# Four heads in a tile, in halves: rotary queries and keys of six windowed attention layers

## The edit

A tile now holds four heads as two halves: 32 features of each head on the 128 partitions, the first and the second half side by side. The two projections of a tile give its two halves, and the weights with exchanged halves go. VectorE multiplies both halves by cosine and then by sine tables in one instruction each; GpSimd adds the products with the halves' order reversed. The scales are no longer an operand of VectorE: GpSimd multiplies them into the tables, eight times for each layer. ScalarE squares both halves, GpSimd adds the halves' squares, and TensorE sums over the 32 features of each head. A phase has four such tiles in place of eight. The scores of a head are two matmuls over 32 rows in place of one over 64; they run in two groups, with a wait between them. The query and key weights arrive in four transfers with runs of 32 numbers.

```diff
...
-    return (keep["shared_b"][:].rearrange("p (u f) -> p u f", u=2), keep["shared_a"][:].rearrange("p (u f) -> p u f", u=2),
-            keep["shared_c"])
+    return keep["shared_a"][:].rearrange("p (u k c) -> p u k c", u=2, k=4), keep["shared_c"]
...
 def load_qk(sp, io, keep, l):
-    wqk, wturn, _ = layer_weights(keep)
+    wqk, _ = layer_weights(keep)
     arrived = keep["qk_in"][l % 2]
-    sp.dma_start(keep["qkcols"][:, l % 2, :], io["qkcols"][l, :, :]).then_inc(arrived, 16)
-    sp.dma_start(wqk[:, l % 2, :], io["Wqkv2"][l, :, 0:2 * INNER]).then_inc(arrived, 16)
-    sp.dma_start(wturn[:, l % 2, :], io["turned2"][l, :, :]).then_inc(arrived, 16)
+    for role in range(2):
+        for f in range(2):
+            split = io["Wqkv2"][l, :, role * INNER:(role + 1) * INNER].rearrange("d (h f e) -> d h f e", h=HEADS, f=2)
+            sp.dma_start(wqk[:, l % 2, 2 * role + f].rearrange("p (h e) -> p h e", h=HEADS), split[:, :, f, :]).then_inc(arrived, 16)
...
     sp.dma_start(keep["edge"][:], io["edge"]).then_inc(keep["tables_in"], 16)
-    sp.dma_start(keep["pairones"][:], io["pairones"]).then_inc(keep["tables_in"], 16)
-    for k in range(4):
+    for k in (0, 2):
         sp.dma_start(keep["shared_c"][:, k, :], io["rope2"][k]).then_inc(keep["tables_in"], 16)
+        for r in range(GROUP):
+            sp.dma_start(keep["shared_c"][HALF * r:HALF * r + HALF, k + 1, :], io["rope2"][k + 1, HALF:2 * HALF, :]).then_inc(keep["tables_in"], 16)
+    for r in range(GROUP):
+        sp.dma_start(keep["qkcols"][HALF * r:HALF * r + HALF], io["qkcols"][:, 0:HALF, :].rearrange("l p k -> p l k")).then_inc(keep["tables_in"], 16)
     load_qk(sp, io, keep, 0)
...
 HEADS_AT_ONCE = HEADS // 2
-TILES = HEADS_AT_ONCE
+QUADS = HEADS_AT_ONCE // GROUP
+TILES = 2 * QUADS
 HID = 341
...
     for j, (p, k) in enumerate(ITEMS2):
+        l, s, g = PHASES[p]
+        if k == 0 and l + 1 < DEPTH:
+            steps += [("tables", l + 1, 2 * (2 * s + g) + f) for f in range(2)]
         for place in range(SLOTS):
...
-        wqk, wturn, tables = layer_weights(keep)
+        wqk, raw_tables = layer_weights(keep)
+        tables = [keep["shared_b"][:].rearrange("p (k f c) -> p k f c", k=4, f=2), sb("tables1", [P, 4, 2, CH])]
...
-        qkcols, pairones, edge, qk_in, tables_in = (keep[k] for k in ("qkcols", "pairones", "edge", "qk_in", "tables_in"))
+        qkcols, edge, qk_in, tables_in = (keep[k] for k in ("qkcols", "edge", "qk_in", "tables_in"))
+        headones = sb("headones", [P, P])
...
-        maskqb = sb("maskqb", [BQ, 1 + len(BORDERS), 4, BK], BF16)
+        maskqb = sb("maskqb", [BQ, 1 + len(BORDERS), QUADS, BK], BF16)
...
-        qk = sb("qk", [P, PHASE_BUFFERS, TILES, SPAN_MAX + WIN])
-        square = sb("square", [P, TILE_BUFFERS, SPAN_MAX + WIN])
+        qk = sb("qk", [P, PHASE_BUFFERS, TILES, 2, SPAN_MAX + WIN])
+        square = sb("square", [P, TILE_BUFFERS, 2, SPAN_MAX + WIN])
+        norm2 = sb("norm2", [P, TILE_BUFFERS, SPAN_MAX + WIN])
...
-        parts = sb("parts", [P, TILE_BUFFERS, 2, SPAN_MAX + WIN])
-        rot = sb("rot", [P, TILE_BUFFERS, SPAN_MAX + WIN])
+        parts = sb("parts", [P, TILE_BUFFERS, 2, 2, SPAN_MAX + WIN])
+        rot = sb("rot", [P, TILE_BUFFERS, 2, SPAN_MAX + WIN])
...
             return ps[:, 1, 0:w] if w > HALF_BANK else ps[:, use % 2, HALF_BANK:HALF_BANK + w]
+
+        def halves(use):
+            w = PAIR_WIDTHS[use]
+            if use < TILES:
+                return ps[:, 4 * (use % 2):4 * (use % 2) + 2, 0:w]
+            return ps[:, 0:2, 0:w] if w > HALF_BANK else ps[:, use % 2, :].rearrange("p (f c) -> p f c", f=2)[:, :, 0:w]
...
             gp.nop().then_inc(divided, 2)
+
+            def make_tables(l, m):
+
+                role, turned_part = m // 4, m // 2 % 2
+                f = m % 2
+                if m == 0:
+                    if l == 0:
+                        gp.wait_ge(tables_in, 16 * TABLE_DMAS)
+                    if l >= 2:
+                        gp.wait_ge(rescaled, TILES * 4 * (l - 1))
+                nc.gpsimd.tensor_scalar(tables[l % 2][:, 2 * role + turned_part, f, 0:XCOLS - 1], raw_tables[:, 2 * role + turned_part, 0:XCOLS - 1],
+                                        qkcols[:, l, 2 * role + f:2 * role + f + 1], -1.0 if turned_part and f else 1.0, ALU.mult, ALU.mult)\
+                    .then_inc(tables_ready, 1)
+
+            for m in range(8):
+                make_tables(0, m)
             for x in (xa[1], xb, gelu, hidden):
...
             gp.wait_ge(maskq_in, 16)
-            nc.gpsimd.tensor_copy(maskqb[:], maskq[:].unsqueeze(2).to_broadcast([BQ, 1 + len(BORDERS), 4, BK]))\
+            nc.gpsimd.tensor_copy(maskqb[:], maskq[:].unsqueeze(2).to_broadcast([BQ, 1 + len(BORDERS), QUADS, BK]))\
                 .then_inc(masks_ready, 1)
...
-                    gp.wait_ge(pair_free[n["pair"] % 2], n["pair"] // 2 + 1)
                     t = tile_no(p, i)
+                    u = t % TILE_BUFFERS
+                    gp.wait_ge(squared, t + 1)
                     if t >= TILE_BUFFERS:
                         gp.wait_ge(rescaled, t - TILE_BUFFERS + 1)
-                    nc.gpsimd.tensor_tensor(rot[:, tile_no(p, i) % TILE_BUFFERS, 0:cols], parts[:, t % TILE_BUFFERS, 0, 0:cols], parts[:, t % TILE_BUFFERS, 1, 0:cols], ALU.add)\
-                        .then_inc(added, 1)
+                    nc.gpsimd.tensor_tensor(norm2[:, u, 0:cols], square[:, u, 0, 0:cols], square[:, u, 1, 0:cols], ALU.add).then_inc(norm2_ready, 1)
+                    gp.wait_ge(pair_free[n["pair"] % 2], n["pair"] // 2 + 1)
+                    nc.gpsimd.tensor_tensor(rot[:, u, :, 0:cols], parts[:, u, 0, :, 0:cols], parts[:, u, 1, ::-1, 0:cols], ALU.add).then_inc(added, 1)
+                elif kind == "tables":
+                    make_tables(*args)
                 elif kind == "divide":
...
                     cols = tile_cols(p, i)[1]
+                    t = tile_no(p, i)
                     act.wait_ge(pair_full, n["pair"] + 1)
-                    nc.scalar.activation(square[:, tile_no(p, i) % TILE_BUFFERS, 0:cols], left(n["pair"]), ACT.Square).then_inc(squared, 1)
+                    if t >= TILE_BUFFERS:
+                        act.wait_ge(norm2_ready, t - TILE_BUFFERS + 1)
+                    nc.scalar.activation(square[:, t % TILE_BUFFERS, :, 0:cols], halves(n["pair"]), ACT.Square).then_inc(squared, 1)
                 elif kind == "squares":
...
                     use = n["pair"]
-                    f = (i % 2) * INNER + (4 * g + i // 2) * P
+                    quad = (QUADS * g + i // 2) * P
                     wait_pair_free(pe, use)
-                    for out, w in ((left, wqk), (right, wturn)):
-                        mm = nc.tensor.matmul(out(use), w[:, l % 2, f:f + P], xa[l % 2][:, c0:c0 + cols], start=True, stop=True)
+                    for f in range(2):
+                        mm = nc.tensor.matmul(halves(use)[:, f, :], wqk[:, l % 2, i % 2 * 2 + f, quad:quad + P], xa[l % 2][:, c0:c0 + cols], start=True, stop=True)
                     mm.then_inc(pair_full, 1)
...
                     cols = tile_cols(p, i)[1]
-                    pe.wait_ge(squared, tile_no(p, i) + 1)
+                    pe.wait_ge(norm2_ready, tile_no(p, i) + 1)
                     wait_free(pe, side_free, n["side"])
-                    nc.tensor.matmul(side(n["side"])[:, 0:cols], pairones[:], square[:, tile_no(p, i) % TILE_BUFFERS, 0:cols], start=True, stop=True).then_inc(side_full, 1)
+                    nc.tensor.matmul(side(n["side"])[:, 0:cols], headones[:], norm2[:, tile_no(p, i) % TILE_BUFFERS, 0:cols], start=True, stop=True).then_inc(side_full, 1)
                 elif kind == "values":
...
                         pe.wait_ge(lowered, j)
-                    banks = score_banks.rearrange("p r (h k) -> p r h k", h=4)
-                    for r in range(2):
-                        nc.tensor.matmul(banks[0:queries, r, :, 0:keys], identb2[0:queries, 0:queries],
-                                         maskqb[0:queries, mask_no(*PHASES[p][:2], k), :, 0:keys], start=True, stop=False)
-                    for c in range(4):
+                    banks = score_banks.rearrange("p r (d b k) -> p r b d k", d=QUADS, b=2)
+                    for b in range(2):
+
                         for r in range(2):
-                            rows = slice(DH * r, DH * r + DH)
-                            mm = nc.tensor.matmul(banks[0:queries, r, c, 0:keys], qk[rows, p % PHASE_BUFFERS, 2 * c, q0:q0 + queries],
-                                                  qk[rows, p % PHASE_BUFFERS, 2 * c + 1, q0:q0 + keys], start=False, stop=c == 3)
+                            nc.tensor.matmul(banks[0:queries, r, b, :, 0:keys], identb2[0:queries, 0:queries],
+                                             maskqb[0:queries, mask_no(*PHASES[p][:2], k), :, 0:keys], start=True, stop=False)
+                        if b:
+                            pe.wait_ge(half_scored, 2 * (j + 1))
```

(37 more changed lines are left out.)

## The computation

```python
DIM = 128; DEPTH = 6; HEADS = 16; DIM_HEAD = 64; WINDOW = 32; QK_SCALE = 8.0
def rotate_half(x):
    x1, x2 = jnp.split(x, 2, -1)
    return jnp.concatenate([-x2, x1], -1)
def attn_layer(x, Wqkv, qs, ksc, Wo):
    q, k, v = (sh(t) for t in jnp.split(x @ Wqkv, 3, -1))    # 16 heads of 64
    q = l2norm(q) * qs                                      # over the 64 of a head
    k = l2norm(k) * ksc
    q = q * cos * scale + rotate_half(q) * sin * scale
    k = k * cos * inv + rotate_half(k) * sin * inv
    out = local_attention(q, k, v)      # 32 keys back, softmax, weights @ v
    return out @ Wo
for i in range(DEPTH):
    x = attn_layer(shift_tokens(x), Wqkv[i], q_scale[i], k_scale[i], Wo[i]) + x
    x = ffn_layer(shift_tokens(x), ln_g[i], ln_b[i], W1[i], b1[i], W2[i], b2[i]) + x
```

## Baseline

| | |
|---|---|
| time, median of 3 executions | 1194.48 us (1191.08 to 1244.56) |
| the profiled execution's own time | 1188.36 us |
| its span on the slowest core, cores | 1186.6 us, 1182.0 to 1186.6 us |
| PE, PEld busy in the span | 975.6 us (82%), 651.9 us (55%) |
| DVE, ACT, POOL busy in the span | 815.6 us (69%), 605.1 us (51%), 445.3 us (38%) |
| granted TensorE clock, mean | 0.927 of full speed |
| granted clock, 820 to 920 us, 1020 to 1120 us, 1120 to 1187 us | 0.98, 0.85, 0.73 |

### Its profile

One profiled execution on the slowest core, in us unless ns is written; L12 is line 12 of the kernel. 1 busy time (PEld: TensorE's weight loads), 2 busy tenths in 40 slices (PEclk: granted clock), 3 DMA queues, 4 the chain that ended last, 5 costly groups with the idle time before them and its releaser, 6 DMA issues. The chain is left out here.

```text
span 1186.6 us, 17617 instructions; the slowest of 8 cores (1182.0 to 1186.6 us)
## 1 busy us (share of the span) xinstructions
PE 975.6 (82%) x5604; PEld 651.9 (55%) x5604; DVE 815.6 (69%) x1414; ACT 605.1 (51%) x1272; POOL 445.3 (38%) x454
## 2 busy tenths in 40 slices
PE   6659888988998899977888988888788888886875
PEld 2335445544554455525665866666566666664754
DVE  2756785678567857546786878787877777864672
ACT  3414344434443444435564766657676576564641
POOL 1203663366437635543341433233233232321220
PEclk9969899989998999989998999999999899997885
DMA  6174115311631253214000030003003002100000
GB/s 197 29 162 85 27 40 126 84 27 39 131 71 27 55 119 73 103 52 135 1 2 1 1 120 7 1 1 126 1 2 125 1 2 87 39 2 0 1 1 5
DMA packets 31579, 62.53 MB, mean 53 GB/s; under 512 B 7584, under 2 KB 17022, under 8 KB 27518
## 3 DMA queue, kind: packets, MB, share of 16 engines
q1 hardware_dynamic: 31488, 61.40, 19.9%
HBM read 29.79 MB, written 0.13 MB: 25 GB/s over the span
## 5 line engine op out<-in xcount | busy, mean ns | idle before, releaser
L422 ACT ACTIVATE pt<-ps 128x460 f32<-128x460 f32 (+3 forms) x256 | 129.9, 521 | 215.6 <-PE ps L555 139.4
L348 POOL TENSOR_TENSOR keysum<-pt,keysum 128x460 f32<-128x460 f32 (+3 forms) x148 | 167.4, 1131 | 117.7 <-ACT pt L422 108.1
L1094 POOL TENSOR_TENSOR rot<-parts 128x192 f32<-128x192 f32 (+6 forms) x192 | 113.4, 593 | 244.1 <-DVE qk L1360 123.3
L1351 DVE SCALAR_TENSOR_TENSOR parts<-ps,qkcols,shared_c 128x224 f32<-128x224 f32 (+12 forms) x384 | 140.5, 411 | 90.1 <-ACT square L1118 79.9
L669 DVE TENSOR_REDUCE mpart<-ps 128x1 f32<-128x1024 f32 (+3 forms) x128 | 140.1, 1117 | 86.1 <-PE ps L529 77.5
L1102 POOL TENSOR_TENSOR probs<-probs,rden_l 96x1024 f32<-96x1024 f32 (+4 forms) x50 | 86.8, 1736 | 178.0 <-DVE rden_l L1382 178.0
L1203 PE MATMUL ps<-xa,shared_b 128*128 128x224 f32 (+12 forms) x384 | 107.8, 364 | 38.8 <-DVE parts L1351 19.3
L554 PE MATMUL ps<-qx,kx 128*128 128x460 f32 (+3 forms) x256 | 116.2, 454 | 18.1 <-ACT qm L440 9.9
L573 PE MATMUL ps<-pt,vv 128*64 128x460 f32 (+3 forms) x512 | 112.5, 552 | 0.0
L529 PE MATMUL ps<-kx,qx 128*128 128x512 f32 (+3 forms) x256 | 89.5, 436 | 26.6 <-DMA km<-shared_a 9.6
L1210 PE MATMUL ps<-square,pairones 128*128 128x224 f32 (+12 forms) x384 | 101.2, 347 | 2.6 <-DVEq L1394 1.1
(11 more groups left out here) (148 smaller groups left out, 1761.2 us busy)
## 6 DMA issues: line engine op xcount, KB each, us to landing
kx<-shared_a SPq DMA_DIRECT2D x24, 256.0 KB, 3.0
kx<-shared_b SPq DMA_DIRECT2D x24, 256.0 KB, 3.4
km<-shared_a SPq DMA_DIRECT2D x24, 256.0 KB, 4.0
shared_b<-in_Wqkv SPq DMA_DIRECT2D x6, 1024.0 KB, 7.1
shared_a<-in_turned SPq DMA_DIRECT2D x6, 1024.0 KB, 9.4
qx<-shared_c SPq DMA_DIRECT2D x64, 64.0 KB, 2.8
wv_l<-in_Wqkv SPq DMA_DIRECT2D x6, 512.0 KB, 10.1
wo_l<-in_Wo SPq DMA_DIRECT2D x6, 512.0 KB, 11.3
```

What stands on the lines that cost most here:

```text
L348: nc.gpsimd.tensor_tensor(out, new, old, ALU.mult if first else ALU.add).then_inc(summed[False], 1)
L422: nc.scalar.activation(pt[:, (KB * n + kb) % PT_BUFFERS, q], score_bank(x)[:, q], ACT.Exp, scale=DH ** -0.5).then_inc(pt_ready, 1)
L1094: nc.gpsimd.tensor_tensor(rot[:, tile_no(p, i) % TILE_BUFFERS, 0:cols], parts[:, t % TILE_BUFFERS, 0, 0:cols], parts[:, t % TILE_BUFFERS, ...
L1351: ins = nc.vector.scalar_tensor_tensor(out=parts[:, t % TILE_BUFFERS, r, 0:cols], in0=src(use), scalar=qkcols[:, l % 2, k:k + 1], in1=tabl ...
```

## Measured

Change in run time: +6.6%.

The changed kernel takes 1270.18 us, the median of 4 executions (1263.07 to 1276.87), against 1193.22 us beside it: a ratio of 1.0657 (95% interval 1.0624 to 1.069), 77 us slower where 64 us less were forecast.

A forecast was written before the change was run, and what follows sets the result against it. TensorE was taken as first limit in the windowed layers, VectorE close behind. 60 to 83 us there, a tenth more for 20 tiles ahead, less about 8 us for tables and stalls, gave 64 us off: 1130 us, range 1080 to 1172.

The forecast's parts named there:

- the sum for TensorE: TensorE, 590 to 1187 us: net 68 us less work, at 82% busy about 83 us of time.
- Halving the projections and the squares' sums: TensorE, windowed layers: four heads in a tile halve 87.5 + 93.7 and 89.6 us, 135 us less.
- The scores: TensorE, windowed layers: the scores double their matmuls, 53.4 us more.
- The wait between the two groups: TensorE, between score groups: perhaps 0.3 us for each of some 47 blocks, about 14 us more.
- 82% busy: TensorE, windowed layers: its busy share, used to turn 68 us less work into about 83 us of time.
- The way to the other side that was named: GpSimd holds back each tile's squares until TensorE runs dry: 0.9 us for each of 96 tiles; slower 0.07.
- A reading that was half right: Windowed layers: TensorE and VectorE take turns in ending each other's waits, so both have to shrink.
- a double product: VectorE products: 0.6 us for a double one against 0.81 us for two, 35 us less.
- additions of squares: GpSimd, windowed layers: gains about 50 us, by the 580 ns of one rotary addition; stays near half busy.
- The eight first tables: Ahead of the first layer: eight tables cut the gain by about 8 us.

## Looking back

### Why the prediction was wrong

The forecast was 1130 us, 64 us less, and the kernel takes 1270.2, 77 us more.

**The main cause is the scores over 32 rows.** With the rest of the change in place and the scores issued as before it, eight 64-row matmuls a block, the kernel took 1188.1 us, 82 us less than 1270.2. With the number, order, groups and wait of the changed scores but 64 rows high it took 1212.9 us. So 57 us come from the height, and 25 from the number, the wait and the masks that are issued in four matmuls a block in place of two. The height works through the granted clock. In the kernel before, with twice as many score matmuls, once over 32 rows and once over 64, a block of 32 score records took 3.74 us with 32 rows and 3.86 with 64, TensorE busy for 3.31 of the 3.40 us at 1.2 GHz in either kernel; then the clock was back at 2.4 GHz behind the 64-row ones (the next projection 1.12 us) and still at 1.2 GHz behind the 32-row ones (2.07 us). In the layers the mean granted clock was 0.92 before, 0.76 after, and 0.85 with the same scores over 64 rows. By the clock's record, the eight cores of the changed kernel have 29 to 33 stretches at the low level there, 304 to 345 us together; with 64 rows they have 28 to 34, 159 to 197 us together: the clock does not fall more often, it returns later. The Trainium skill, "TensorE: Matmul & The Clock Gate", section "What's actually happening", has the throttle as the default, and the clock set by how busy TensorE has been. The trace agrees in so far as the clock falls behind waits (in the changed kernel TensorE had stood idle 2.89 us ahead of 749.25 us, and from 750.9 to 755 us the clock was at 0.50); it differs in a stretch of the changed kernel with 32-row scores and masks, where TensorE was busy 5.20 of 5.20 us and the clock stayed at 0.50.

**The step that failed** was the sum for TensorE: 68 us less work after 590 us. TensorE's busy time there rose from 489.6 to 554.3 us, 65 more. These are the terms:

- Halving the projections and the squares' sums was put at 135 us, half of three groups added up. The two groups of projections overlap, 149.0 us together and not 181.2, and the halved matmuls ran at a lower clock: 108 us less.
- The scores were put at 53.4 us more: they grew by 76.8 (53.4 to 130.2).
- The masks were put at nothing: 15.6 us more (27.9 to 43.5).
- The wait between the two groups was put at 14 us: TensorE stood idle for 0.0 us ahead of score matmuls.
- The clock had no term: all work was priced at the durations of the kernel before, where it was 0.92 after 590 us, and it fell to 0.76. Five groups that nobody touched grew by 58 us: the value projection from 56.9 to 76.9, the output projection from 36.5 to 51.1, the weighing from 41.3 to 52.0, the turning from 46.0 to 53.2, the first feed-forward matmul from 32.5 to 37.9.

**Where the gain of the halved work went.** Even with the 64-row scores the change is only 0.9956 of before, 5 us less. Projections and sums of squares covered 169.0 + 100.8 us of TensorE in the layers before and 97.1 + 66.3 in that kernel, 106 less. TensorE's busy time fell by only 44 of these, from 528.2 to 484.2: the clock went from 0.92 to 0.83, and other work became longer (the value projection 61.4 to 68.9 us, the output projection 36.5 to 44.8). And its idle time in the layers rose by 42, from 118.4 to 160.3 us: ahead of the sums it waits 65.0 us for GpSimd's additions. Issuing the halved matmuls twice in that kernel brought the clock to 0.87 and cost 51 us of time. Turning busy time into time by "82% busy" has no place for either.

**The way to the other side that was named** was GpSimd holding back each tile's squares. It is there: TensorE waits 62.8 us for GpSimd's additions in the layers, and a kernel with the sums one step later (20.7 us) took 1230.2 us, 40 less; its cores have 23 to 26 stretches at the low level. It isn't the main cause: that kernel is still 1.0284 of before, and beside the 64-row scores the same step brought 11 us (1188.1 to 1177.5), with masks in four matmuls a block against it. That a wait costs more where the clock then stays low for longer fits these figures, but is not shown.

**A reading that was half right** was that TensorE and VectorE end each other's waits. VectorE ended 28.1 of the 29.0 us of TensorE's waits ahead of the projections; but of VectorE's 74.5 us of waits ahead of its products in the kernel before, 64.4 were ended by ScalarE's squares.

**What held or came near.** VectorE: 0.6 us estimated for a double product, 0.527 and 0.546 measured; its busy time after 590 us fell by 36 us (435.7 to 399.5) where 47 were estimated. ScalarE's fell over the layers from 392.3 to 308.6 us, and GpSimd's rose from 199.2 to 272.5, with 52.1 us of additions of squares after 590 us where 50 were estimated. The eight first tables took 5.4 us and moved the first projection by 1 us, not 8.

What stays open is how the clock's loss with 64-row scores (0.83, and 0.82 with the waits for GpSimd mostly gone) divides between fewer 128-row matmuls and the waits that remain.

### What to carry to other kernels

Price TensorE's work at the clock that it will have after the change, not at that of the trace before: here the clock went from 0.92 to 0.83 with half of the projections and sums gone, even without the 32-row scores. Where groups of work overlap, take the time that they cover together, not their sum. Splitting a contraction into 32-row matmuls cost more here than their number: look at the granted clock in the stretch behind them, and at a matmul that was not touched. And try the parts one by one: here the part that paid and the part that cost were in one change.

### What was not expected of the hardware

- TensorE busy without a gap stayed at 1.2 GHz with 32-row scores and their masks (759.2 to 764.4 us of the changed kernel, busy 5.20 of 5.20 us, clock 0.50), and the same number of 64-row scores left the cores 159 to 197 us at that level in place of 304 to 345.
- The height of a score matmul does not change its own time much: 32 records took 3.86 us with 64 rows and 3.74 with 32, begun at the high level and ended at the low one. The Trainium skill, "TensorE: Matmul & The Clock Gate", section "Why this matters for your kernels", has a single 32-row matmul take the same time as a 128-row one; the trace agrees as far as 32 and 64 rows.
- The height has no fixed price: 32 rows in place of 64, with all else equal, cost some 18 us in the kernel before (1234 less 1215.6), where the cores have 9 to 14 stretches at the low level in the layers, and 57 in the changed one, where they have 28 to 34.
